# Attention loop of a gated cross-attention kernel: another order of the work on TensorE, ScalarE and VectorE

## Chip, cores and metric

One core of a Trainium2 chip. The metric is device time in microseconds (us) of one execution of the whole program, median of several runs.

## The reference, cut to what matters

Four blocks are added to x (2 x 1024 x 256) one after the other, each behind a tanh gate: a cross-attention, a routed mixture of experts, a second cross-attention, and a two-layer local transformer. The change lies in the two cross-attentions, which share their code (layer 0 and layer 1):

```python
qh = _split_heads(q @ Wq.T + bq)      # q = layernorm(x), 16 heads of 16
kh = _split_heads(k @ Wk.T + bk)      # k = v = ctx, 154 keys for each of 2 batches
vh = _split_heads(v @ Wv.T + bv)
scores = jnp.einsum('bhqd,bhkd->bhqk', qh, kh) * scale
probs = jax.nn.softmax(scores, axis=-1)
ctx = jnp.einsum('bhqk,bhkd->bhqd', probs, vh)
x = ctx.transpose(0, 2, 1, 3).reshape(q.shape[0], -1, D)
return x @ Wo.T + bo
```

Layer 1 does the same with the attention kept only for the top fifth of the queries of each head; its mask enters as one factor (the tile `kept`).

## The kernel before, in words

The program is a row of stages. Each stage is a block in which every engine has its own hand-written list of instructions, and a barrier of all engines (line 65) ends it. `project` makes queries, keys and values; `attend` (from line 585) is the loop that the change touches, and runs once for each layer.

`attend` goes over 16 tiles of 128 queries. Each engine calls its own `step(i, b)` 18 times (16 tiles and a lag of 2): in step n it works on tile n (scores), on tile n-1, called n1 (probabilities and values), and on tile n-2, called n2 (normalising and the output projection). There is no scheduler: the order within `step` is the order on the engine, and semaphores hold engines back. The work of one tile:

- POOL splits the queries into a high and a low part (`ad_q`, `ad_q1l`), lines 670 and 673.
- **Main scores**, TensorE line 699: 24 matmuls, 128 main keys of each head, four at a time in four row groups of the array, into four banks of `ad_psS`. **Rest scores**, lines 104 to 106 by way of `split_product`: the 26 remaining keys of each head, six matmuls into a fifth bank of `ad_psS`. There is one copy of `ad_psS`, so the main scores of a tile wait for the four main subtractions of the tile ahead (semaphore `s_sub`).
- VectorE: four row maxima (line 871), `normalise()` of tile n2 (lines 842 to 848), the rest maximum (877), the joint maximum (879), four subtractions into `ad_pm` (884) and one into `ad_pr` (887), then `output()` of tile n2 (855, 860, 862).
- ScalarE: exponentials in place, two for the main keys (824) and one for the rest (826).
- TensorE `weights(g)`, line 734: transposes of the probabilities into two banks of `ad_psT`; ScalarE copies each to `ad_pT` (811); TensorE `values(g)`, line 760, and the values of the rest, line 780, accumulate in `ad_psO`.
- ScalarE copies `ad_psO` to `ad_cu` (800), TensorE transposes it back into `ad_psO` (706), VectorE normalises it to `ad_cx` (842 to 848), TensorE transposes that (741, `context()`), ScalarE copies it (804), TensorE multiplies by the output weights (751, `output()`), and VectorE adds the result to x (855).

Layer 0 carries one more load: in each step a piece of the last block's weights comes from memory (`ad_raw`), ScalarE rounds it to the high part (`ad_high`, 819), POOL subtracts for the low part (682), and both are stored.

In a step n before the change, TensorE does: main scores of n, transpose of `ad_cu` (n2), rest scores of n, weights 0 and 1, values 0, weights 2, context, values 1, weights 3, values 2, weights 4, output, values 3, values of the rest. ScalarE does: `ad_cu`, five copies to `ad_pT` (with the context copy after the third), `ad_high`, then the three exponentials.

Of the kernel before, what the change touches and what calls it, by code (L numbers as in the profile page):

```python
# [23 lines left out]
ACT = mybir.ActivationFunctionType  # L24
AX = mybir.AxisListType

P = 128
B, S, D = 2, 1024, 256
T = B * S
NT = T // P  # L30
TB = S // P
# [7 lines left out]
HB = 4  # L39
NG = H // HB  # L40
# [5 lines left out]
def wait(eng, sem, value):  # L46

    if isinstance(value, int) and value <= 0:
        return
    eng.wait_ge(sem, value)  # L50
# [534 lines left out]
def attend(nc, keep, pre, layer, qT, kmain, krest, vmain, vrest, woT, gbo, kept, A, split, early):  # L585
# [3 lines left out]
    with ExitStack() as ctx:  # L589
# [3 lines left out]
        pm = c.sb("pm", [P, B, H, KMAIN])  # L593
# [4 lines left out]
        cu = c.sb("cu", [P, B, NG * P])  # L598
# [4 lines left out]
        if layer == 0:  # L603
            raw = c.sb("raw", [P, B, CHUNK])
            high = c.sb("high", [P, B, CHUNK], F32R)
# [81 lines left out]
        def _(pe):  # L687
            def step(i, b):
                n = B * i + b
                _, _, n1, have1 = lagged(i, b, 1)  # L690
                _, _, n2, have2 = lagged(i, b, 2)
                if not isinstance(i, int) or i < TB:
                    pe.wait_ge(s_q1, 2 * n + 2)
                    wait(pe, s_sub, 5 * n - 1)
                    for m in range(KC):
                        for part, (q, keys) in enumerate(((q1, kmain[0]), (q1, kmain[1]), (q1l, kmain[0]))):
                            for g in range(NG):
                                rows, heads = slice(RW * g, RW * (g + 1)), slice(2 * g, 2 * g + 2)
                                mm = pe.matmul(psS[:, g, m * 2 * KMAIN:(m + 1) * 2 * KMAIN], q[rows, b, m, :],  # L699
                                               keys[rows, b, m, heads, :].rearrange("p h k -> p (h k)"),  # L700
                                               start=(part == 0), stop=(part == 2))
                    mm.then_inc(s_s, 1)
                if have2:
                    pe.wait_ge(s_cu, n2 + 1)
                    for g in range(NG):
                        mm = pe.transpose(psO[:, g * P:(g + 1) * P], cu[:, b, g * P:(g + 1) * P], keep.ident[:])
                    mm.then_inc(s_tc, 1)
                if not isinstance(i, int) or i < TB:
                    wait(pe, s_sub, 5 * n)
                    for m in range(KC):  # L710
                        keys = [part[:, b, m].rearrange("p h w -> p (h w)") for part in krest]
                        mm = split_product(pe, psS[:, NG, :].rearrange("p (g m x) -> p m g x", m=KC, x=2 * RW)[:, m],
                                           [((q1[:, b, m, :], q1l[:, b, m, :]), keys)])
                    mm.then_inc(s_s, 1)
                a = (b - 1) % B


# [28 lines left out]
                def output():  # L746
                    pe.wait_ge(s_cte, n2 + 1)
                    if have1:
                        pe.wait_ge(s_pte, 5 * n1 + 4)
                    for k in range(KC):  # L750
                        mm = pe.matmul(psT[:, bank(6), 0:D], cxT[:, b, k, :], woT[:, k, :],
                                       start=(k == 0), stop=(k == KC - 1))
                    mm.then_inc(s_o, 1)
# [10 lines left out]
                if have1:  # L764
                    weights(0)
                    weights(1)
                    values(0)
                    weights(2)
                    if have2:
                        context()  # L770
                    values(1)
                    weights(3)
                    values(2)
                    weights(4)
                    if have2:
                        output()
                    values(3)
                    pe.wait_ge(s_pte, 5 * n1 + NG + 1)
                    for g in range(NG):
                        mm = pe.matmul(psO[:, g * P:(g + 1) * P], vrest[:, a, g].rearrange("p j w -> p (j w)"),  # L780
                                       pT[:, a, NG, g * P:(g + 1) * P], start=False, stop=(g == NG - 1),
                                       skip_group_check=True)
                    mm.then_inc(s_av, 1)
                elif have2:
                    context()
                    output()

            steps(pe, step, LAG)

        @block.scalar  # L790
        def _(act):
            act.preload_act_table(ACT.Exp)

            def step(i, b):
                n = B * i + b
                _, a, n1, have1 = lagged(i, b, 1)
                _, _, n2, have2 = lagged(i, b, 2)
                if have2:
                    act.wait_ge(s_av, n2 + 1)
                    act.activation(cu[:, b, :], psO[:, :], ACT.Identity).then_inc(s_cu, 1)  # L800

                def context():
                    act.wait_ge(s_ct, n2 + 1)
                    act.activation(cxT[:, b].rearrange("p k q -> p (k q)"), psT[:, (b + 3) % 2, 0:D],
                                   ACT.Identity).then_inc(s_cte, 1)

                if have1:
                    for g in range(NG + 1):
                        act.wait_ge(s_pt, 5 * n1 + g + 1)
                        place = g if g < 3 else g + 1  # L810
                        act.activation(pT[:, a, g, :], psT[:, (b + place) % 2, :], ACT.Identity).then_inc(s_pte, 1)  # L811
                        if have2 and g == 2:
                            context()
                elif have2:
                    context()
                if layer == 0 and (not isinstance(i, int) or i < TB):
                    act.wait_ge(s_raw[b], 16 * (i + 1))
                    wait(act, s_split[b], 32 * i)
                    act.activation(high[:, b], raw[:, b], ACT.Identity).then_inc(s_high, 1)
                if not isinstance(i, int) or i < TB:  # L820
                    for g in range(0, NG, 2):
                        act.wait_ge(s_sub, 5 * n + g + 2)
                        heads = pm[:, b, g * HB:(g + 2) * HB, :].rearrange("p h k -> p (h k)")
                        act.activation(heads, heads, ACT.Exp).then_inc(s_e, 1)
                    act.wait_ge(s_sub, 5 * n + NG + 1)
                    act.activation(pr[:, b, :, 0:KREST], pr[:, b, :, 0:KREST], ACT.Exp).then_inc(s_e, 1)

            steps(act, step, LAG)

        @block.vector  # L830
        def _(dve):
# [3 lines left out]
            def step(i, b):  # L835
# [32 lines left out]
                if live:  # L868
                    dve.wait_ge(s_s, 2 * n + 1)
                    for g in range(NG):  # L870
                        dve.tensor_reduce(mx[:, b, g * HB:(g + 1) * HB],  # L871
                                          psS[:, g, :].rearrange("p (h k) -> p h k", k=KMAIN), AX.X, ALU.max)
                    if have2:
                        normalise()
                    dve.wait_ge(s_s, 2 * n + 2)
                    rests = psS[:, NG, :].rearrange("p (h w) -> p h w", w=RW)[:, :, 0:KREST]
                    dve.tensor_reduce(mr[:, b, :], rests, AX.X, ALU.max).then_inc(s_mx, 1)
# [1735 lines left out]
```

## Time and profile before

| | |
|---|---|
| median of 3 runs | 1975.06 us (1974.61 to 1978.74) |
| the profiled execution | 1977.68 us, span of its instructions 1976.0 us |
| busy, share of the span | PE 1607.5 us (81%), VectorE 1194.9 (60%), ScalarE 878.1 (44%), GpSimd 911.5 (46%) |
| attention loop of layer 0 | first scores at 64.10 us, last output at 240.67 us |
| attention loop of layer 1 | first scores at 1028.30 us, last output at 1202.66 us |

The span runs from the first to the last instruction; the execution's own time is 1.68 us longer. A timeline row gives the start, the duration, the engine and the line of an instruction (or of several that follow each other on their engine), and in brackets how long the engine had stood idle before it and for whom. A later row's start minus an earlier one's is the pitch from one to the other. A matmul's duration is its latency, and neighbours overlap, so on TensorE pitches are read, not durations.

### The profile page before, as it was taken

The numbers are of one execution on the slowest core, as the hardware profiler recorded it, in microseconds if no ns is written. First come the engines' busy times: TensorE is split into PE (matmuls) and PEld (weight loads), VectorE is DVE, ScalarE is ACT, GpSimd is POOL, SyncE is SP. The second block draws the span as 40 slices with busy tenths as digits, with TensorE's granted clock in tenths as the row PEclk, the third lists the DMA queues.
The fourth block names the chain that finished last, engine by engine and source line by source line (L and its number), as shares of the span: only waits on it lengthen the run. The fifth ranks groups of instructions, "written<-read, shape, count | busy, mean of one in ns | idle before, by whom it ended". The sixth has DMA issues, their size and how long they took to land. (4 is left out here: it accounts for less than half of the span.)

```text
span 1976.0 us, 35269 instructions
## 1 busy us (share of the span) xinstructions
PE 1607.5 (81%) x11180; PEld 1219.4 (62%) x11181; DVE 1194.9 (60%) x3305; ACT 878.1 (44%) x2065; POOL 911.5 (46%) x918
## 2 busy tenths in 40 slices
PE   3788786799999999905418885799999989999985
PEld 2566543577777777602106664688888778888874
DVE  6577568433333333378677774677777767777752
ACT  1466531233333333301205552566666656666651
POOL 4233242477677777504011114656545546556530
PEclk8899998899999999957759996899999999999998
DMA  2233222266665547381010003000000220000001
GB/s 76 99 125 125 91 89 65 64 199 210 211 212 183 175 145 251 121 341 33 0 71 20 1 2 98 1 1 1 1 1 6 82 79 16 1 1 1 1 1 43
DMA packets 84961, 160.45 MB, mean 81 GB/s; under 512 B 19372, under 2 KB 61408, under 8 KB 81760
## 3 DMA queue, kind: packets, MB, share of 16 engines
q1 hardware_dynamic: 66016, 103.69, 16.0%
q0 software_dynamic: 18816, 55.07, 8.5%
q8 instruction: 76, 1.25, 0.3%
q14 instruction: 53, 0.43, 0.1%
HBM read 115.81 MB, written 42.81 MB: 80 GB/s over the span
## 5 line engine op out<-in xcount | busy, mean ns | idle before, releaser
L1587 PE MATMUL ex_psG<-dp_wgu,ex_xT 128*128 x672 | 244.2, 486 | 0.2
L1630 DVE TENSOR_TENSOR ex_hd<-ex_sg,ex_psG 128x176 f32<-128x176 f32 x168 | 56.8, 338 | 279.3 <-ACT ex_sg L1617 279.3
L2027 POOL TENSOR_TENSOR tl_ta<-tl_ta,tl_tb 128x512 f32<-128x512 f32 x64 | 84.6, 1323 | 286.3 <-DVE tl_tb L2379 286.3
L1560 POOL DMA_INDIRECT moe_outs<-ex_yo,ex_idxs x168 | 165.9, 987 | 88.2 <-issue 53.7
L1554 POOL DMA_INDIRECT ex_xg<-moe_rows,ex_idxb x168 | 163.2, 971 | 52.1 <-issue 45.1
L1593 PE MATMUL ex_psD<-dp_wd,ex_hT 128*128 x672 | 172.6, 379 | 0.6 <-ACT ex_hT L1612 0.6
L2267 ACT ACTIVATE tf_pm<-tf_pm,tl_nb,tl_rqk 128x256 f32<-128x256 f32 x256 | 151.0, 594 | 9.8 <-DVE tl_nb L2410 9.3
L1593 PEld LDWEIGHTS ex_psD<-dp_wd,ex_hT 128*128 128x128 f32 x672 | 127.6, 190 | 44.8 <-issue 0.8
L1587 PEld LDWEIGHTS ex_psG<-dp_wgu,ex_xT 128*128 128x128 f32 x672 | 114.3, 190 | 64.0 <-issue 14.6
L811 ACT ACTIVATE ad_pT<-ad_psT 128x512 f32<-128x512 f32 x160 | 92.2, 596 | 120.9 <-PE ad_psT L734 120.9
L2021 POOL TENSOR_TENSOR tf_pm<-tf_pm,tl_ri 128x1024 f32<-128x1024 f32 x64 | 126.1, 1990 | 3.9 <-DVE tl_ri L2417 3.9
L1607 ACT ACTIVATE ex_xT<-ex_psX 128x256 f32<-128x256 f32 x168 | 64.4, 383 | 137.2 <-PE ex_psX L1574 134.3
L1617 ACT ACTIVATE ex_sg<-ex_psG 128x176 f32<-128x176 f32 x168 | 53.3, 317 | 160.4 <-PE ex_psG L1587 160.4
L871 DVE TENSOR_REDUCE ad_mx<-ad_psS 128x4 f32<-128x512 f32 x128 | 79.5, 683 | 69.9 <-PE ad_psS L699 69.9
L677 POOL TENSOR_TENSOR ad_xb<-keep_x_sb,at_gbo 128x256 f32<-128x256 f32 x32 | 23.3, 727 | 212.9 <-DVE keep_x_sb L855 212.9
L104 PE MATMUL tl_psS<-tl_hnT,tf_w_hi 128*128 128x256 f32 (+1 forms) x384 | 113.1, 295 | 2.6 <-DVE tl_hnTl L2455 2.6
L2042 POOL TENSOR_TENSOR tl_rqk<-tl_sc,keep_minus_half 128x8 f32<-128x8 f32 x64 | 107.8, 1684 | 6.3 <-DVE tl_sc L2447 5.5
L106 PE MATMUL tl_psS<-tl_hnT,tf_w_lo 128*128 128x256 f32 (+1 forms) x384 | 110.1, 287 | 0.0
L105 PE MATMUL tl_psS<-tl_hnTl,tf_w_hi 128*128 128x256 f32 (+1 forms) x384 | 109.7, 286 | 0.0
L104 PE MATMUL tl_psA<-ea_wqkv_hi,tl_hT 128*128 128x512 f32 x192 | 84.7, 441 | 16.5 <-POOL tl_xm L2008 6.5
L2403 DVE CUSTOM_DVE_ANT_0 tf_pm<-tl_psS,tf_mask 128x256 f32<-128x256 f32 x256 | 93.0, 419 | 6.7 <-PE tl_psS L2187 6.4
L2127 PE MATMUL tl_psE<-tf_w,tf_hid 128*128 128x256 f32 (+1 forms) x384 | 95.0, 392 | 1.1 <-DVE tf_hid L2393 1.1
(365 smaller groups left out, 4407.2 us busy)
## 6 DMA issues: line engine op xcount, KB each, us to landing
dp_wgu<-L_ffn_guT SPq DMA_DIRECT2D x64, 352.0 KB
co_a<-moe_outs SPq DMA_DIRECT2D x16, 1024.0 KB
dp_wd<-L_ffn_dT SPq DMA_DIRECT2D x64, 176.0 KB
ad_raw<-tf_split SPq DMA_DIRECT2D x16, 426.5 KB
tfw_hi<-ad_high SPq DMA_DIRECT2D x16, 426.5 KB, 2.5
tfw_lo<-ad_low SPq DMA_DIRECT2D x16, 426.5 KB, 2.9
ea_wqkv_hi<-tfw_hi SPq DMA_DIRECT2D x2, 1536.0 KB, 6.4
ea_wqkv_lo<-tfw_lo SPq DMA_DIRECT2D x2, 1536.0 KB, 9.3
```

The lines of the kernel that those rows point to most:

```text
L104: pe.matmul(out, ah, bh, start=(first and n == 0), stop=False)
L105: pe.matmul(out, ah, bl, start=False, stop=False)
L106: mm = pe.matmul(out, al, bh, start=False, stop=(last and n == len(parts) - 1))
L1554: pool.indirect_dma_start(out=xg[:, t.s, :], out_offset=None, in_=dp.rows, in_offset=bass.IndirectOffsetOnAxis(ap=idxb[:, t.s:t.s + 1], ax ...
L1560: pool.indirect_dma_start(out=dp.outs, out_offset=bass.IndirectOffsetOnAxis(ap=idxs[:, u.s:u.s + 1], axis=0), in_=yo[:, u.s, :], in_offset ...
L1587: mm = pe.matmul(psG[:, a.par, 0:2 * EI], xT[:, a.par, k, :], wgu[:, bass.ds(expert_a % RING, 1), k, :], start=(k == 0), stop=(k == KC - 1))
L1593: mm = pe.matmul(psD[:, d.par, 0:D], hT[:, d.par, k, :], wd[:, bass.ds(expert_d % RING, 1), k, :], start=(k == 0), stop=(k == 1))
L2021: pool.tensor_tensor(pm[:, p.s % 2, heads, :], pm[:, p.s % 2, heads, :], ri[:, p.s % 2, heads, None].to_broadcast([P, IC, 2 * P]), ALU.mul ...
L2042: pool.tensor_tensor(rqk[:, a.s % 2, heads], sc[:, heads], keep.power[:, 0:HEADS], ALU.pow).then_inc(s_rq, 1)
L2127: mm = pe.matmul(psE[:, t * D:(t + 1) * D], hid[0:n, k, t * P:(t + 1) * P], tf.w2[0:n, k, :], start=(k == 0), stop=(k == FC - 1))
L2267: ins = act.activation(pm[:, t.s % 2, s, :], pm[:, t.s % 2, s, :], ACT.Exp, bias=nb[:, s:s + 1], scale=rqk[:, t.s % 2, HEADS + s:HEADS + s ...
L2403: ins = dve.tensor_tensor_reduce(pm[:, a.s % 2, s, :], scores_of(s), mask, 1.0, 3 * MASKED, ALU.add, ALU.max, mx[:, s:s + 1])
```

## The change

TensorE (the row after `+`/`-` in the diff): the main scores become a function, `scores(n)`. Tile n+1's main scores are issued in step n, between `output()` and `values(3)`; tiles 0 and 1 get theirs in step 0. A step then begins with the rest scores of n, and the transpose of `ad_cu` comes behind them. ScalarE: `ad_high` moves in front of the copies to `ad_pT`, and the first exponential of tile n between the fourth and the fifth copy. VectorE: `normalise()` moves in front of the fourth row maximum. No instruction of these three engines is added or taken away; GpSimd's and the DMA queues' lists stay as they are.

```diff
@@ -689,7 +689,9 @@
                 n = B * i + b
                 _, _, n1, have1 = lagged(i, b, 1)
                 _, _, n2, have2 = lagged(i, b, 2)
-                if not isinstance(i, int) or i < TB:
+
+                def scores(n):
+                    b = n % B
                     pe.wait_ge(s_q1, 2 * n + 2)
                     wait(pe, s_sub, 5 * n - 1)
                     for m in range(KC):
@@ -700,18 +702,21 @@
                                                keys[rows, b, m, heads, :].rearrange("p h k -> p (h k)"),
                                                start=(part == 0), stop=(part == 2))
                     mm.then_inc(s_s, 1)
-                if have2:
-                    pe.wait_ge(s_cu, n2 + 1)
-                    for g in range(NG):
-                        mm = pe.transpose(psO[:, g * P:(g + 1) * P], cu[:, b, g * P:(g + 1) * P], keep.ident[:])
-                    mm.then_inc(s_tc, 1)
-                if not isinstance(i, int) or i < TB:
+
+                if n == 0:
+                    scores(0)
+                if i < TB:
                     wait(pe, s_sub, 5 * n)
                     for m in range(KC):
                         keys = [part[:, b, m].rearrange("p h w -> p (h w)") for part in krest]
                         mm = split_product(pe, psS[:, NG, :].rearrange("p (g m x) -> p m g x", m=KC, x=2 * RW)[:, m],
                                            [((q1[:, b, m, :], q1l[:, b, m, :]), keys)])
                     mm.then_inc(s_s, 1)
+                if have2:
+                    pe.wait_ge(s_cu, n2 + 1)
+                    for g in range(NG):
+                        mm = pe.transpose(psO[:, g * P:(g + 1) * P], cu[:, b, g * P:(g + 1) * P], keep.ident[:])
+                    mm.then_inc(s_tc, 1)
                 a = (b - 1) % B
 
 
@@ -774,6 +779,8 @@
                     weights(4)
                     if have2:
                         output()
+                    if n + 1 < NT:
+                        scores(n + 1)
                     values(3)
                     pe.wait_ge(s_pte, 5 * n1 + NG + 1)
                     for g in range(NG):
@@ -784,6 +791,8 @@
                 elif have2:
                     context()
                     output()
+                if n == 0:
+                    scores(1)
 
             steps(pe, step, LAG)
 
@@ -804,6 +813,17 @@
                     act.activation(cxT[:, b].rearrange("p k q -> p (k q)"), psT[:, (b + 3) % 2, 0:D],
                                    ACT.Identity).then_inc(s_cte, 1)
 
+                live = i < TB
+                if layer == 0 and live:
+                    act.wait_ge(s_raw[b], 16 * (i + 1))
+                    wait(act, s_split[b], 32 * i)
+                    act.activation(high[:, b], raw[:, b], ACT.Identity).then_inc(s_high, 1)
+
+                def exponentials(g):
+                    act.wait_ge(s_sub, 5 * n + g + 2)
+                    heads = pm[:, b, g * HB:(g + 2) * HB, :].rearrange("p h k -> p (h k)")
+                    act.activation(heads, heads, ACT.Exp).then_inc(s_e, 1)
+
                 if have1:
                     for g in range(NG + 1):
                         act.wait_ge(s_pt, 5 * n1 + g + 1)
@@ -811,17 +831,14 @@
                         act.activation(pT[:, a, g, :], psT[:, (b + place) % 2, :], ACT.Identity).then_inc(s_pte, 1)
                         if have2 and g == 2:
                             context()
+                        if live and g == 3:
+                            exponentials(0)
                 elif have2:
                     context()
-                if layer == 0 and (not isinstance(i, int) or i < TB):
-                    act.wait_ge(s_raw[b], 16 * (i + 1))
-                    wait(act, s_split[b], 32 * i)
-                    act.activation(high[:, b], raw[:, b], ACT.Identity).then_inc(s_high, 1)
-                if not isinstance(i, int) or i < TB:
-                    for g in range(0, NG, 2):
-                        act.wait_ge(s_sub, 5 * n + g + 2)
-                        heads = pm[:, b, g * HB:(g + 2) * HB, :].rearrange("p h k -> p (h k)")
-                        act.activation(heads, heads, ACT.Exp).then_inc(s_e, 1)
+                if live:
+                    if not have1:
+                        exponentials(0)
+                    exponentials(2)
                     act.wait_ge(s_sub, 5 * n + NG + 1)
                     act.activation(pr[:, b, :, 0:KREST], pr[:, b, :, 0:KREST], ACT.Exp).then_inc(s_e, 1)
 
@@ -870,8 +887,8 @@
                     for g in range(NG):
                         dve.tensor_reduce(mx[:, b, g * HB:(g + 1) * HB],
                                           psS[:, g, :].rearrange("p (h k) -> p h k", k=KMAIN), AX.X, ALU.max)
-                    if have2:
-                        normalise()
+                        if have2 and g == 2:
+                            normalise()
                     dve.wait_ge(s_s, 2 * n + 2)
                     rests = psS[:, NG, :].rearrange("p (h w) -> p h w", w=RW)[:, :, 0:KREST]
                     dve.tensor_reduce(mr[:, b, :], rests, AX.X, ALU.max).then_inc(s_mx, 1)
```

TensorE, one tile of layer 0 in the middle of the loop, before, from the transposes of `ad_pr` (weights 4) on:

```order
L734 MATMUL ad_psT<-keep_ident,ad_pr 128x128 x4
L751 MATMUL ad_psT<-at_woT,ad_cxT 128x256 x2
L760 MATMUL ad_psO<-ad_pT,at_vmain 32x128 x4
L780 MATMUL ad_psO<-ad_pT,at_vrest 128x128 x4
L699 MATMUL ad_psS<-at_kmain,ad_q 128x256 x4
L699 MATMUL ad_psS<-at_kmainl,ad_q 128x256 x4
L699 MATMUL ad_psS<-at_kmain,ad_q1l 128x256 x4
```

The same place in the changed kernel (lines 701, 718, 739, 756, 765 and 787 are 699, 706, 734, 751, 760 and 780 of before):

```order
L739 MATMUL ad_psT<-keep_ident,ad_pr 128x128 x4
L756 MATMUL ad_psT<-at_woT,ad_cxT 128x256 x2
L701 MATMUL ad_psS<-at_kmain,ad_q 128x256 x4
L701 MATMUL ad_psS<-at_kmainl,ad_q 128x256 x4
L701 MATMUL ad_psS<-at_kmain,ad_q1l 128x256 x4
```

```order
L765 MATMUL ad_psO<-ad_pT,at_vmain 32x128 x4
L787 MATMUL ad_psO<-ad_pT,at_vrest 128x128 x4
L104 MATMUL ad_psS<-at_krest,ad_q 128x4x64
L105 MATMUL ad_psS<-at_krestl,ad_q 128x4x64
L106 MATMUL ad_psS<-at_krest,ad_q1l 128x4x64
```

The second piece follows the first (three repeated rows of the main scores and three of the rest scores are not shown). The main scores, which stood behind the values of the rest, now stand in front of the last `values`; behind the values of the rest come the rest scores, and then the transposes of `ad_cu` (line 718).

ScalarE, one tile of layer 0, before:

```order
L800 ACTIVATE ad_cu<-ad_psO 128x512
L811 ACTIVATE ad_pT<-ad_psT 128x512 x3
L804 ACTIVATE ad_cxT<-ad_psT 128x256
L811 ACTIVATE ad_pT<-ad_psT 128x512 x2
L819 ACTIVATE ad_high<-ad_raw 128x853
L824 ACTIVATE ad_pm<-ad_pm 128x1024 x2
L826 ACTIVATE ad_pr<-ad_pr 128x16x26
```

and in the changed kernel:

```order
L809 ACTIVATE ad_cu<-ad_psO 128x512
L820 ACTIVATE ad_high<-ad_raw 128x853
L831 ACTIVATE ad_pT<-ad_psT 128x512 x3
L813 ACTIVATE ad_cxT<-ad_psT 128x256
L831 ACTIVATE ad_pT<-ad_psT 128x512
L825 ACTIVATE ad_pm<-ad_pm 128x1024
L831 ACTIVATE ad_pT<-ad_psT 128x512
L825 ACTIVATE ad_pm<-ad_pm 128x1024
L843 ACTIVATE ad_pr<-ad_pr 128x16x26
```

`ad_high` went to second place, and one exponential stands in front of the last copy to `ad_pT`.

VectorE, one tile of layer 0, in the changed kernel; before, the four maxima stood together and the reciprocal and `ad_cx` behind them:

```order
L888 TENSOR_REDUCE ad_mx<-ad_psS 128x4 x3
L859 RECIPROCAL ad_rc<-ad_psO 128x16
L865 TENSOR_TENSOR ad_cx<-ad_psO,ad_rc 128x256
L888 TENSOR_REDUCE ad_mx<-ad_psS 128x4
L894 TENSOR_REDUCE ad_mr<-ad_psS 128x16
L896 TENSOR_TENSOR ad_mx<-ad_mx,ad_mr 128x16
L901 TENSOR_TENSOR ad_pm<-ad_psS,ad_mx 128x512 x4
```

The reciprocal and `ad_cx` moved up by one maximum.

## Rows read from the trace of the kernel before

**Rows 1.** Timeline of one tile of layer 0, TensorE; columns as told above.

```profile
144.23 0.39 PE L699 MATMUL ad_psS<-at_kmain,ad_q 32*128 32x256 f32 x4
...
144.92 0.29 PE L699 MATMUL ad_psS<-at_kmain,ad_q1l 32*128 32x256 f32 x4
...
146.23 0.66 PE L706 MATMUL ad_psO<-keep_ident,ad_cu 128*128 128x128 f32 x4 [1.01 <-ACT ad_cu L800]
...
146.64 0.36 PE L104 MATMUL ad_psS<-at_krest,ad_q 128*128 128x256 f32 x1
...
147.44 1.03 PE L734 MATMUL ad_psT<-keep_ident,ad_pm 128*128 128x128 f32 x8
...
148.81 0.42 PE L760 MATMUL ad_psO<-ad_pT,at_vmain 128*32 128x128 f32 x8 [0.34 <-ACT ad_pT L811]
...
152.01 1.10 PE L751 MATMUL ad_psT<-at_woT,ad_cxT 128*128 128x256 f32 x4
...
153.05 0.42 PE L760 MATMUL ad_psO<-ad_pT,at_vmain 128*32 128x128 f32 x8
...
153.40 1.16 PE L780 MATMUL ad_psO<-ad_pT,at_vrest 128*128 128x128 f32 x8
...
154.49 0.39 PE L699 MATMUL ad_psS<-at_kmain,ad_q 32*128 32x256 f32 x4
```

**Rows 2.** Timeline, the same stretch, ScalarE.

```profile
145.59 0.58 ACT L800 ACTIVATE ad_cu<-ad_psO 128x512 f32<-128x512 f32 x1
...
148.07 1.09 ACT L811 ACTIVATE ad_pT<-ad_psT 128x512 f32<-128x512 f32 x2 [1.90 <-PE ad_psT L734]
...
151.27 0.60 ACT L811 ACTIVATE ad_pT<-ad_psT 128x512 f32<-128x512 f32 x1 [0.54 <-PE ad_psT L734]
...
152.71 0.91 ACT L819 ACTIVATE ad_high<-ad_raw 128x853 fp32r<-128x853 f32 x1
...
153.51 1.99 ACT L824 ACTIVATE ad_pm<-ad_pm 128x1024 f32<-128x1024 f32 x2
```

**Rows 3.** Timeline, the same stretch, VectorE and GpSimd.

```profile
145.26 2.48 DVE L871 TENSOR_REDUCE ad_mx<-ad_psS 128x4 f32<-128x512 f32 x4 [1.41 <-PE ad_psS L699]
...
146.71 0.73 POOL L673 TENSOR_TENSOR ad_q1l<-at_qT,ad_q 128x256 fp32r<-128x256 f32 x1
...
149.11 2.48 DVE L884 TENSOR_TENSOR ad_pm<-ad_psS,ad_mx 128x512 f32<-128x512 f32 x4
...
153.16 0.48 DVE L855 SCALAR_TENSOR_TENSOR keep_x_sb<-ad_psT,keep_gates,ad_xb 128x256 f32<-128x256 f32 x1 [1.06 <-PE ad_psT L751]
```

**Rows 4.** Timeline, layer 0, TensorE at the first tiles and at the last.

```profile
79.72 0.66 PE L734 MATMUL ad_psT<-keep_ident,ad_pr 128*128 128x128 f32 x4
...
92.95 0.39 PE L699 MATMUL ad_psS<-at_kmain,ad_q 32*128 32x256 f32 x4
...
216.05 0.39 PE L699 MATMUL ad_psS<-at_kmain,ad_q 32*128 32x256 f32 x4
...
228.30 0.66 PE L706 MATMUL ad_psO<-keep_ident,ad_cu 128*128 128x128 f32 x4 [1.92 <-ACT ad_cu L800]
...
228.79 1.04 PE L734 MATMUL ad_psT<-keep_ident,ad_pm 128*128 128x128 f32 x8
```

**Rows 5.** Timeline, layer 1, TensorE at the first tiles, mid-way, and last.

```profile
1044.40 0.66 PE L734 MATMUL ad_psT<-keep_ident,ad_pr 128*128 128x128 f32 x4
...
1056.92 0.39 PE L699 MATMUL ad_psS<-at_kmain,ad_q 32*128 32x256 f32 x4
...
1111.71 0.43 PE L760 MATMUL ad_psO<-ad_pT,at_vmain 128*32 128x128 f32 x8 [0.96 <-DVE ad_cx L848]
...
1177.87 0.39 PE L699 MATMUL ad_psS<-at_kmain,ad_q 32*128 32x256 f32 x4
...
1189.13 0.66 PE L706 MATMUL ad_psO<-keep_ident,ad_cu 128*128 128x128 f32 x4 [1.12 <-ACT ad_cu L800]
```

**Rows 6.** Tile ad_raw: who ended its engines' idle time, us, times.

```profile
  DMA ad_raw<-tf_split: 2.1, 1
```

## The prediction, as it was put on record

> **What bounds the kernel now.** The change lies in the two attention loops alone, and a barrier ends each, so a microsecond saved in a loop comes off the time. I read the timeline of one tile of layer 0 first, engine by engine; the reader is to see that no engine is busy all the time, and that a ring of waits goes round all of them. Main scores start at 144.23 and again at 154.49 [rows 1]; from the first and last of twelve such laps the lap is (216.05 - 92.95) / 12 = 10.26 us [rows 4]. ScalarE ends its list of a tile with the exponentials, then copies `ad_cu` at 145.59 [rows 2]; TensorE has stood 1.01 us for that copy [rows 1] although the values that it copies were there long before, because `ad_high` (0.80 from 152.71 to 153.51) and the exponentials stand in front of it. Behind it everything waits in turn: ScalarE 1.90 us for the first transposes [rows 2], VectorE 1.41 us for main scores and 1.06 us for the output [rows 3]. So in layer 0 the ring is ScalarE's list plus TensorE's answer to it. Layer 1 has no `ad_high`; its lap is (1177.87 - 1056.92) / 12 = 10.08 us, and there TensorE stands 0.96 us in front of `values(0)` for `ad_cx`, since VectorE normalises only after four maxima [rows 5].
>
> **The change, part by part.** Nothing is added, so each term is a place in the order.
>
> *TensorE.* In the new order a lap is this sum of pitches, each from a place where the same two things follow each other or where the first is followed by as much:
> - main scores to values 3: the last group of four starts 0.69 after the first (144.23 to 144.92), one group more is 0.12, and I add 0.12 for the change of the array's division: 0.93. This pair stands nowhere in the trace. Below: 0.75, with nearly no gap. Above: 1.03, the pitch at which VectorE finds all scores written (144.23 to 145.26), that is, with the array emptied first [rows 1, 3]. I take the value between, nearer to the upper row.
> - values 3 to values of the rest: 0.35 (153.05 to 153.40).
> - values of the rest to rest scores: 1.09 (153.40 to 154.49, where main scores follow now).
> - rest scores to the transposes of `ad_cu`: 0.80 (146.64 to 147.44, where other transposes follow now).
> - those transposes to weights 0: 0.49 (228.30 to 228.79, a step without scores) [rows 4].
> - weights 0 to values 0: 1.37 (147.44 to 148.81), which keeps the wait of 0.34 for ScalarE.
> - values 0 to output: 3.20 (148.81 to 152.01).
> - output to main scores: 1.04 (152.01 to 153.05, where values 3 follow now).
>
> All others are [rows 1]. The sum is **9.27 us**. The wait of 1.01 for the copy is gone because the copy now runs beside the rest scores: from the start of the values of the rest it needs 1.16 (their length) and then 0.64 (145.59 to 146.23), 1.80 together, against 1.09 + 0.80 = 1.89 on TensorE [rows 1, 2]. That cover is thin: ScalarE later by 0.1 shows at once.
>
> The Trainium skill, "TensorEngine Tiling (Array Packing)", Key Properties, says that a change of the tiling mode drains the array. By that rule the first pitch is the upper one and the lap 9.37, some 2.6 us more over both loops; the same rule speaks for the change in that out to scores, scores to values 3, values 3 to rest values are three mode changes where four stood.
>
> *ScalarE.* Does its list fit? The fourth copy to `ad_pT` starts 2.46 after values 0 (148.81 to 151.27); it takes 0.60, and behind it stand an exponential 1.00 (half of 1.99), the last copy 0.60, and the second exponential with the rest's, 1.34 (from 153.51 to the next `ad_cu`, at 145.59 + 10.26, is 2.34 for all three). So the last copy ends 4.66 after values 0, and values of the rest start 3.20 + 1.04 + 0.93 + 0.35 = 5.52 after: 0.86 to spare. `ad_cu` could start 6.00 after values 0, and its data come at 5.52 + 1.16 = 6.68: 0.68 to spare. `ad_high` now stands ahead of the first copy of a tile: `ad_cu` 0.58 and `ad_high` 0.91 end 3.93 after main scores, and the first copy's data come 0.63 after weights 0 (147.44 to 148.07), at 0.93 + 0.35 + 1.89 + 0.49 + 0.63 = 4.29. So it costs nothing, hidden by TensorE's transposes; without that cover it would cost 0.8 a lap, in layer 0 only [rows 1, 2].
>
> *VectorE.* The transposes of `ad_cu` end 3.17 + 0.66 = 3.83 after main scores. Three maxima (3 x 0.62, from 1.03 on) are done by 2.9, so VectorE now stands about 0.9 for them. From the start of the maxima to the first subtraction it needs 3.85 without a wait (145.26 to 149.11); 1.86 of it lies ahead of the wait, 1.99 behind, then 2.48 of subtractions: done at 8.30, and the next main scores start at 9.27. 0.97 to spare in layer 0, less one small operation in layer 1 [rows 1, 3]. Normalising goes on at 3.83 and `ad_cx` is there before values 0 at 5.03, so layer 1's wait of 0.96 goes too. The output's addition comes 1.15 after output (152.01 to 153.16), 0.11 after scores, and runs until VectorE's next maxima are due.
>
> *GpSimd and the queues.* Their lists stay. The split queries are ready at 146.71 + 0.73 and used at 154.49, 7.05 later [rows 1, 3]; a lap shorter by one leaves most of that.
>
> *The sum.* Twelve laps: layer 0 saves 12 x (10.258 - 9.27) = 11.9 us, layer 1 12 x (10.079 - 9.27) = 9.7. The start: main scores of tile 2 now follow weights 4 of the first tile by 0.49, and one lap with some 0.4 for ScalarE's list (the first lap has no output to cover it) brings tile 3's: 79.72 + 0.49 + 9.27 + 0.4 = 89.9 instead of 92.95, 3.1 saved; layer 1 by the same sum 1044.40 + 10.16 = 1054.6 instead of 1056.92, 2.4 saved. The end: from the last main scores to the transposes at 228.30 and 1189.13 it takes 12.25 and 11.26 now. Changed, no scores follow output, ScalarE's list decides: 3.17 + 0.49 + 1.37 + 2.46, then 3.54 and 0.64, 11.67; 0.6 saved in layer 0, 0.4 lost in layer 1 [rows 4, 5]. In all 15.6 + 11.7 = **27 us**. From the profiled execution's 1977.68 that gives 1950.7; the median of the runs lies 2.6 below that execution, so I put the median at **1948**.
>
> **The rivals.**
> - *The array pays more for the new neighbours.* If it empties at this change and loads weights only afterwards, the pair costs 1.03 + 0.35, and the thin cover of the `ad_cu` copy goes: lap 9.7 to 9.8. Over 26 laps (24, and the first of each loop) the gain is 27 - 26 x 0.5 = 14 us: 1961. For it: the pair is not in the trace. Against: values 3 to the values of the rest is such a change too, and the whole pitch there is 0.35 [rows 1].
> - *The splitting of weights decides layer 0.* `ad_high` now stands ahead of the copies, so a late piece from memory would hold the whole lap. Then only layer 1 gains: 1975 - 12 = 1963. Against: ScalarE waited for a piece once in 16 [rows 6], and `ad_high` moves by less than the rest of the ring.
> - *VectorE becomes the ring, and it is slower.* Main scores now stand in front of values 3, so if the fourth subtraction is late, the values of the rest, `ad_cu`, its transposes and `normalise`, which now stands amid the maxima that lead to the next subtractions, all are late: a ring of 8.30 us by the rows. It takes over from 0.97 more, and is slower than before from 1.96 more in layer 0 and some 1.6 in layer 1, for instance if the stretch from scores to `ad_cu` takes 5.2 instead of 3.2. At a lap of 10.6 the 24 laps cost 24 x 0.43 = 10, less 5 kept at the start and end: 1980. Against: every operation in that ring has its row, and two reasons would have to meet.
> - *TensorE is quicker than I sum it.* With no wait at values 0 and no gap at the pair the lap is 8.8: 26 x 0.45 = 12 more: 1936.
> - *The order does nothing*, because something that I do not see ends the loops: 1975. Against: the idle times in the rows lie on the ring.
>
> **How the numbers follow.** A difference under about 0.2% (4 us) can't be told from none here. Forecast 0.73, whose own range is 1942 to 1953 (lap 9.09 to 9.37 over 26 laps, -5 to +3, and 2 us for the spread of executions); dearer pair 0.11; split 0.03; quicker TensorE 0.06; no change 0.03; slower VectorE ring 0.04. Faster: 0.73 + 0.11 + 0.03 + 0.06 = 0.93; same 0.03; slower 0.04. The range reaches into the two neighbours: 1940 to 1957.
>
> **What would show it.** In the changed profile: laps of about 9.3 in both layers, no wait of TensorE for `ad_cu` above 0.2, `ad_high` ending before the first copy's data, VectorE standing 0.9 for the transposes of `ad_cu` amid its maxima, values 3 within 1.0 of main scores. Wrong: main scores that wait for VectorE's subtraction (the VectorE ring), ScalarE waiting for `ad_raw`, or a lap above 9.6.

## The result and the profile after

The changed kernel takes 1947.20 us (median of 4 runs, 1945.67 to 1949.49) where the kernel before, timed beside it, takes 1974.84 (4 runs, 1973.74 to 1978.74): a ratio of 0.9858, 95% interval 0.984 to 0.9875, so 27.6 us are saved. The profiled execution took 1949.49 us with a span of 1947.8, against 1977.68 and 1976.0 before. The busy times of the page hardly moved:

```profile
PE 1607.8 (83%) x11180; PEld 1219.5 (63%) x11181; DVE 1196.1 (61%) x3305; ACT 878.4 (45%) x2065; POOL 911.6 (47%) x918
```

First the laps, from the timeline of the changed kernel, TensorE, at the main scores of tile 3, of the last tile, and at the transposes of `ad_cu` in the step behind that; layer 0, then layer 1 (the rows of before are [rows 4, 5]).

```profile
90.95 0.39 PE L701 MATMUL ad_psS<-at_kmain,ad_q 32*128 32x256 f32 x4
...
201.56 0.39 PE L701 MATMUL ad_psS<-at_kmain,ad_q 32*128 32x256 f32 x4
...
212.98 0.66 PE L718 MATMUL ad_psO<-keep_ident,ad_cu 128*128 128x128 f32 x4 [0.69 <-ACT ad_cu L809]
...
1039.32 0.39 PE L701 MATMUL ad_psS<-at_kmain,ad_q 32*128 32x256 f32 x4
...
1149.92 0.39 PE L701 MATMUL ad_psS<-at_kmain,ad_q 32*128 32x256 f32 x4
...
1161.34 0.66 PE L718 MATMUL ad_psO<-keep_ident,ad_cu 128*128 128x128 f32 x4 [0.69 <-ACT ad_cu L809]
```

Twelve laps lie between tile 3 and tile 15: (201.56 - 90.95) / 12 = 9.22 us in layer 0 and (1149.92 - 1039.32) / 12 = 9.22 in layer 1, where 10.26 and 10.08 stood. Both layers now have the same lap, so what decides it can have nothing to do with `ad_high`, which layer 1 does not have.

Next, one such lap of layer 0: the rows of TensorE, ScalarE and VectorE that the readings below need, in the order of their start (PEld is TensorE loading weights).

```profile
137.04 0.39 PE L701 MATMUL ad_psS<-at_kmain,ad_q 32*128 32x256 f32 x4
...
137.74 0.28 PE L701 MATMUL ad_psS<-at_kmain,ad_q1l 32*128 32x256 f32 x4
...
137.95 0.43 PE L765 MATMUL ad_psO<-ad_pT,at_vmain 128*32 128x128 f32 x8
138.08 1.89 DVE L888 TENSOR_REDUCE ad_mx<-ad_psS 128x4 f32<-128x512 f32 x3
...
138.31 1.16 PE L787 MATMUL ad_psO<-ad_pT,at_vrest 128*128 128x128 f32 x8
...
139.22 0.36 PE L104 MATMUL ad_psS<-at_krest,ad_q 128*128 128x256 f32 x1
...
139.50 0.60 ACT L809 ACTIVATE ad_cu<-ad_psO 128x512 f32<-128x512 f32 x1 [0.82 <-PE ad_psO L787]
...
140.00 0.91 ACT L820 ACTIVATE ad_high<-ad_raw 128x853 fp32r<-128x853 f32 x1
140.15 0.42 PEld L718 LDWEIGHTS ad_psO<-keep_ident,ad_cu 128*128 128x128 f32 x4 [0.18 <-ACT ad_cu L809]
140.16 0.66 PE L718 MATMUL ad_psO<-keep_ident,ad_cu 128*128 128x128 f32 x4
...
140.65 1.04 PE L739 MATMUL ad_psT<-keep_ident,ad_pm 128*128 128x128 f32 x8
140.85 0.26 DVE L859 RECIPROCAL ad_rc<-ad_psO 128x16 f32<-128x16 f32 x1 [0.88 <-PE ad_psO L718]
...
141.28 1.09 ACT L831 ACTIVATE ad_pT<-ad_psT 128x512 f32<-128x512 f32 x2 [0.38 <-PE ad_psT L739]
...
142.03 0.43 PE L765 MATMUL ad_psO<-ad_pT,at_vmain 128*32 128x128 f32 x8 [0.34 <-ACT ad_pT L831]
...
142.91 2.48 DVE L901 TENSOR_TENSOR ad_pm<-ad_psS,ad_mx 128x512 f32<-128x512 f32 x4
...
144.98 1.05 ACT L825 ACTIVATE ad_pm<-ad_pm 128x1024 f32<-128x1024 f32 x1
...
145.22 1.10 PE L756 MATMUL ad_psT<-at_woT,ad_cxT 128*128 128x256 f32 x4
...
145.92 0.59 ACT L831 ACTIVATE ad_pT<-ad_psT 128x512 f32<-128x512 f32 x1
...
146.26 0.39 PE L701 MATMUL ad_psS<-at_kmain,ad_q 32*128 32x256 f32 x4
```

Read TensorE downwards: main scores 137.04, values 3 at 137.95, values of the rest 138.31, rest scores 139.22, transposes of `ad_cu` 140.16, weights 0 at 140.65, values 0 at 142.03, output 145.22, main scores again 146.26. The pitches are 0.91 + 0.36 + 0.91 + 0.94 + 0.49 + 1.38 + 3.19 + 1.04 = 9.22. ScalarE stands idle 0.82 in front of `ad_cu` (139.50) for its data, its `ad_high` is over (140.91) before the first copy's data (141.28), and its first exponential runs at 144.98, between the last two copies. VectorE stands 0.88 amid its maxima for the transposes of `ad_cu` (140.85).

The waits of the changed kernel's layer 0 between 100 and 190 us (engine, line, what it waited for: total, times, longest) hold no wait of TensorE's main scores for VectorE's subtraction. In front of the transposes of `ad_cu` the weight load still waits 0.2 a lap and the matmul no longer does; before, it was 1.22 on the weight load of the same tile and 1.01 on its matmul [rows 1]:

```profile
DVE ad_rc L859 <- PE ad_psO L718: 8.9, 10, 0.9
...
PEld ad_psO L718 <- ACT ad_cu L809: 1.8, 10, 0.2
```

Where the 28.2 us between the two profiled executions come from, by the same marks in both (first main scores, those of tile 3, those of tile 15, transposes in the step behind):

| us saved | layer 0 | layer 1 |
|---|---|---|
| first main scores to those of tile 3 | 28.85 - 25.49 = 3.4 | 28.62 - 25.89 = 2.7 |
| twelve laps | 12.5 | 10.35 |
| last main scores to the transposes | 12.25 - 11.42 = 0.8 | 11.26 - 11.42 = -0.2 |
| behind the transposes | 0 | 13.53 - 12.57 = 1.0 |

That is 30.6; 2.4 went the other way outside the loops (1.36 of it ahead of the first main scores, at 65.46 instead of 64.10). That 1.36 differs from execution to execution and is no effect of the order: of the kernels below, whose work ahead of the loop is the same, E1 and E8 begin at 63.9 and 64.0, E5 and E7 at 65.3 and 65.8. The 1.0 behind the last transposes lies in the last output's four matmuls, with the same work on TensorE ahead of them, and the granted clock differs there. By the table of windows (length; busy time of TensorE, its weight loads, VectorE, ScalarE and GpSimd with counts; granted clock; DMA share; GB/s), before and then after:

```profile
1198.00:1200.00 2.00, 0.54 (x3) 0.20 (x2) 0.86 (x3) 0.38 (x1) 0.00 (x0) 0.85 0.00 0
1200.00:1203.00 3.00, 2.07 (x4) 1.17 (x4) 0.86 (x3) 0.00 (x0) 0.00 (x0) 0.50 0.00 0
```

```profile
1170.20:1172.20 2.00, 0.53 (x3) 0.20 (x2) 0.86 (x3) 0.38 (x1) 0.00 (x0) 1.00 0.00 0
1172.00:1174.00 2.00, 1.13 (x4) 0.68 (x4) 0.61 (x3) 0.17 (x1) 0.00 (x0) 1.00 0.00 0
```

Before, those four ran at a granted clock of 0.50, the 1.2 GHz level, and took 2.07; after, at 1.00, the 2.4 GHz level, 1.13. TensorE was busy 0.54 and 0.53 of the 2.00 us ahead of them. It is not bound to the old order: E5 below has the changed order on TensorE, and at the end of its layer 0 the same four matmuls took 1.96 us at a granted clock of 0.53, where the changed kernel took 1.13. Why the clock fell in one execution and not in the other is not settled, and the prediction has no term for it.

### The profile page after: what moved, and what is told of

The parts are those of the page before. It is cut to its first block and busy times, and to the rows that moved or that the text cites. A ratio compares the mean times of both kernels' runs of the same rounds, so it can differ in the third digit from the quotient of the medians.

```text
span 1947.8 us, 35269 instructions
## 1 busy us (share of the span) xinstructions
PE 1607.8 (83%) x11180; PEld 1219.5 (63%) x11181; DVE 1196.1 (61%) x3305; ACT 878.4 (45%) x2065; POOL 911.6 (47%) x918
## 5 line engine op out<-in xcount | busy, mean ns | idle before, releaser
L1604 PEld LDWEIGHTS ex_psG<-dp_wgu,ex_xT 128*128 128x128 f32 x672 | 114.5, 190 | 63.9 <-issue 14.1
```

What stands on the lines that cost most here:

```text
L1604: mm = pe.matmul(psG[:, a.par, 0:2 * EI], xT[:, a.par, k, :], wgu[:, bass.ds(expert_a % RING, 1), k, :], start=(k == 0), stop=(k == KC - 1))
```

## Experiments

Every kernel was timed four or five times beside the kernel before: E1 to E4 in one series (before: 1975.15 us), E5 to E8 in another (before: 1976.56 us). Diffs are against the changed kernel. Laps are counted from tile 3 to tile 15 as above, layer 0 / layer 1.

**E1: TensorE's part alone.** ScalarE and VectorE keep the order of before.

```diff
-                live = i < TB
-                if layer == 0 and live:
...
-                        if live and g == 3:
-                            exponentials(0)
...
+                if layer == 0 and (not isinstance(i, int) or i < TB):
+                    act.wait_ge(s_raw[b], 16 * (i + 1))
...
+                    for g in range(0, NG, 2):
...
-                        if have2 and g == 2:
-                            normalise()
+                    if have2:
+                        normalise()
```

> Only TensorE's part of the change; ScalarE and VectorE as before. Theory (the ring of pitches): layer 1's lap 9.22 us as in the full change, since there ScalarE's old list is short enough; layer 0's lap 9.54, since there ScalarE's old list decides (last copy starts 3.40 after values 0, then 0.50, ad_high 0.80, exponentials 2.34, the ad_cu copy 0.64, transposes to values 0 1.86). Time about 1952, some 4 to 5 us above the full change. Rival (ScalarE's order is what made the gain): laps of 10.0 or more, 1970 or above.

Measured: 1953.66 us, ratio 0.9892 (0.9877 to 0.9907); laps 9.54 / 9.22. ScalarE's rows, and TensorE's transposes at the end:

```profile
146.85 0.60 ACT L820 ACTIVATE ad_pT<-ad_psT 128x512 f32<-128x512 f32 x1 [0.34 <-PE ad_psT L739]
147.34 0.91 ACT L828 ACTIVATE ad_high<-ad_raw 128x853 fp32r<-128x853 f32 x1
...
148.15 1.99 ACT L833 ACTIVATE ad_pm<-ad_pm 128x1024 f32<-128x1024 f32 x2
...
150.04 0.55 ACT L835 ACTIVATE ad_pr<-ad_pr 128x416 f32<-128x416 f32 x1
...
150.48 0.59 ACT L809 ACTIVATE ad_cu<-ad_psO 128x512 f32<-128x512 f32 x1
...
151.12 0.66 PE L718 MATMUL ad_psO<-keep_ident,ad_cu 128*128 128x128 f32 x4 [0.30 <-ACT ad_cu L809]
```

From the last copy at 146.85 on, ScalarE has no gap: `ad_high`, three exponentials, `ad_cu`. TensorE waits 0.30 in front of its transposes, and the lap is 9.22 + 0.32. In layer 1, without `ad_high`, the lap is that of the full change. There ScalarE even has time to spare without any move of its exponentials, by the waits of layer 1 (1050 to 1140 us):

```profile
ACT ad_cu L809 <- PE ad_psO L787: 3.6, 10, 0.4
```

So TensorE's part alone brings 21.5 of the 27.6 us. What is missing is 6.5 us to the changed kernel, where 4 to 5 were expected; E3 tells where they lie.

**E2: TensorE's and ScalarE's part, VectorE as before.**

```diff
-                        if have2 and g == 2:
-                            normalise()
+                    if have2:
+                        normalise()
```

> TensorE's and ScalarE's parts, VectorE normalises behind four maxima as before. Theory: laps 9.22 in both layers, 1947, since VectorE waits for the transposes of ad_cu at that place anyway (0.9 us at the third maximum, then 0.3 at the fourth). Rival (the place of normalise carries layer 1's gain): layer 1's lap 0.6 longer, 1955.

Measured: 1946.8 us, ratio 0.9851 (0.9838 to 0.9865); laps 9.22 / 9.22. The waits of its layer 0 show what VectorE's part did:

```profile
DVE ad_rc L859 <- PE ad_psO L718: 2.9, 10, 0.3
```

With `normalise()` behind the fourth maximum VectorE still stands 0.3 a lap for the same transposes; in front of it, 0.9. The work was moved into a wait, and beside TensorE's part the move is worth nothing.

**E3: TensorE's and VectorE's part, ScalarE as before.**

```diff
-                live = i < TB
-                if layer == 0 and live:
...
-                        if live and g == 3:
-                            exponentials(0)
...
+                if layer == 0 and (not isinstance(i, int) or i < TB):
+                    act.wait_ge(s_raw[b], 16 * (i + 1))
```

> TensorE's and VectorE's parts, ScalarE as before. Theory: as with TensorE's part alone, laps 9.54 and 9.22, 1952. Rival (the three parts need each other): laps near 10, 1965 or above.

Measured: 1953.82 us, ratio 0.9894 (0.9878 to 0.9909); laps 9.54 / 9.22, E1's. So ScalarE's part is the other 7 us (1953.82 against E2's 1946.8 in the same series). By the marks of the table above, E3 against E2, 3.8 us are layer 0's twelve laps, 3.2 its start and end, and 0.9 the start and end of layer 1 (together 7.9 between the two profiled executions): most of it lies in layer 0, but only half in the laps.

**E4: ScalarE's and VectorE's part, TensorE as before.**

```diff
-                def scores(n):
-                    b = n % B
+                if not isinstance(i, int) or i < TB:
...
+                if have2:
+                    pe.wait_ge(s_cu, n2 + 1)
...
-                    if n + 1 < NT:
-                        scores(n + 1)
```

> ScalarE's and VectorE's parts, TensorE as before. Theory: the ring from main scores over three maxima and normalise to values 0 decides: layer 0 9.54, layer 1 9.75 (one small operation more), so 13.6 us of gain, 1961. Rival (nothing is gained without TensorE's order): 1975.

Measured: 1953.45 us, ratio 0.9896 (0.988 to 0.9911); laps 9.27 / 9.48. This is a miss by 0.27 us a lap in both layers. The ring is the expected one, by the waits of layer 1 (1060 to 1150 us), where values 0 wait for `ad_cx`:

```profile
PE ad_psO L760 <- DVE ad_cx L856: 6.4, 10, 0.7
```

and by the timeline of layer 0:

```profile
142.35 0.43 PE L760 MATMUL ad_psO<-ad_pT,at_vmain 128*32 128x128 f32 x8 [0.43 <-DVE ad_cx L856]
...
144.81 0.60 ACT L822 ACTIVATE ad_pT<-ad_psT 128x512 f32<-128x512 f32 x1 [0.53 <-PE ad_psT L734]
...
145.30 1.05 ACT L816 ACTIVATE ad_pm<-ad_pm 128x1024 f32<-128x1024 f32 x1
...
146.24 0.59 ACT L822 ACTIVATE ad_pT<-ad_psT 128x512 f32<-128x512 f32 x1
...
146.94 1.16 PE L780 MATMUL ad_psO<-ad_pT,at_vrest 128*128 128x128 f32 x8
```

ScalarE's chain inside it was summed too long. By the durations that the prediction uses, the last copy would end 2.46 + 0.60 + 1.00 + 0.60 = 4.66 after values 0. The rows show pitches that are 0.11 shorter than the durations: the copy of 0.60 is followed 0.49 later (144.81 to 145.30), the exponential of 1.05 by the last copy 0.94 later (145.30 to 146.24). So the last copy ends 4.48 after values 0 (146.24 + 0.59 = 146.83), and the values of the rest follow 4.59 after values 0. That accounts for 0.18 of the 0.27; the rest is not traced to a term. The Trainium skill, "ScalarE: Activation LUTs", in the section "What ACT_TABLE_LOAD costs", states that ScalarE instructions in direct succession overlap by about 93 ns. These rows come near that, at 0.11 us.

E1 and E4 save 21.5 and 21.7 us, each nearly four fifths of what both parts save together: either one opens the ring, and the parts cannot be added.

**E5: only the first exponential moved on ScalarE, `ad_high` back behind the copies.**

```diff
-                if layer == 0 and live:
-                    act.wait_ge(s_raw[b], 16 * (i + 1))
...
                     context()
+                if layer == 0 and live:
+                    act.wait_ge(s_raw[b], 16 * (i + 1))
```

> The full change, but ad_high back in its old place behind the last copy to ad_pT (the exponential stays moved). Theory: ScalarE is then free for the ad_cu copy 6.6 to 6.7 us after values 0 and that copy's data come at 6.68, so layer 0's lap is 9.2 to 9.3 and the time 1947 to 1949. Rival (moving ad_high by itself is worth its 0.80 in each lap of layer 0): 1957.

Measured: 1948.0 us, ratio 0.9856 (0.9841 to 0.9871); laps 9.22 / 9.22. Moving `ad_high` is worth nothing in the laps once one exponential has left the end of the list. The reverse, `ad_high` moved and the exponentials left at the end, was not run. But E1's layer 1, whose list has no `ad_high` and keeps the exponentials at the end, has the lap of 9.22 too, with 0.4 to spare; so either of the two moves is probably enough.

**E6: the transposes of `ad_cu` in front of the rest scores again, all else as changed.**

```diff
+                if have2:
+                    pe.wait_ge(s_cu, n2 + 1)
...
                 if i < TB:
                     wait(pe, s_sub, 5 * n)
...
-                if have2:
-                    pe.wait_ge(s_cu, n2 + 1)
```

> The full change, but in TensorE's step the transposes of ad_cu stand in front of the rest scores again. Theory (the rest scores cover the ad_cu copy): TensorE waits for the copy 0.9 us and makes the rest scores afterwards, so each lap is 0.7 longer, 9.9 in both layers, and the time is about 1966. Rival (only the place of the main scores matters): 1947.

Measured: 1964.43 us, ratio 0.9942 (0.9929 to 0.9956); laps 9.93 / 9.93, 0.71 more. The waits of layer 0 (100 to 190 us) show the price of the lost cover on the transposes' matmul, and the timeline what sets it:

```profile
PE ad_psO L711 <- ACT ad_cu L809: 6.2, 9, 0.7
...
142.43 1.16 PE L787 MATMUL ad_psO<-ad_pT,at_vrest 128*128 128x128 f32 x8
...
144.28 0.66 PE L711 MATMUL ad_psO<-keep_ident,ad_cu 128*128 128x128 f32 x4 [0.69 <-ACT ad_cu L809]
```

From the values of the rest to the transposes it is 1.85 (142.43 to 144.28) with nothing of TensorE between, and 1.85 in the changed kernel (138.31 to 140.16) with the rest scores between. So in both it is the `ad_cu` copy that decides when the transposes start, and in front of them the rest scores cost nothing. In this ring the place of six short matmuls, in front of the wait instead of behind it, is worth 16 us (against E5's 1948.0 in the same series).

**E7: more work in front of that wait.** Weights 0 go ahead of the transposes of `ad_cu`, weights 1 and 2 ahead of values 0.

```diff
-                if have2:
+                def unnormalised():
...
                     weights(0)
+                    if have2:
+                        unnormalised()
                     weights(1)
-                    values(0)
                     weights(2)
+                    values(0)
```

> The full change, and weights 0 in front of the transposes of ad_cu, weights 1 and 2 behind them and in front of values 0; VectorE normalises behind three maxima. Theory: TensorE's own lap falls to about 8.45, and VectorE's ring (transposes of ad_cu at 3.4 after main scores, 0.66, 1.99 of work, 2.48 of subtractions) is then the longer one, 8.55 in layer 0 and 8.75 in layer 1: 1932. Rival (TensorE's waits only move): 1947.

Measured: 1933.4 us, ratio 0.9785 (0.9772 to 0.9798); laps 8.74 / 8.95, some 0.2 above what I had put. The waits of layer 1 (1030 to 1130 us) show the ring:

```profile
DVE ad_rc L862 <- PE ad_psO L718: 11.7, 11, 1.1
...
PE ad_psS L701 <- DVE ad_pm L904: 3.3, 11, 0.3
```

VectorE stands 1.1 a lap for the transposes, which now come later, with one maximum still to do behind them, and main scores wait 0.3 for its subtraction. That is the prediction's VectorE ring, which the change itself does not reach. In layer 0 one lap from 125.54 to 134.28 is 3.42 to the transposes, 0.63 to the reciprocal, 2.06 to the first subtraction, 2.48 of subtractions, and 0.15 from their end to the next main scores: 8.74. My sum had no term for that last 0.15, and 1.99 for the 2.06.

**E8: E7 with `normalise()` behind the fourth maximum,** so that VectorE has work while it would stand. 

```diff
                     weights(0)
+                    if have2:
+                        unnormalised()
                     weights(1)
-                    values(0)
                     weights(2)
+                    values(0)
...
-                        if have2 and g == 2:
-                            normalise()
+                    if have2:
+                        normalise()
```

> As the kernel before this one, but VectorE normalises behind four maxima. Theory: one maximum less behind the wait takes 0.6 off VectorE's ring, so TensorE's order decides, 8.45 in both layers: 1928. Rival (VectorE's place costs nothing here either, as in the run with TensorE's and ScalarE's parts): the same as the kernel before this one.

Measured: 1927.21 us, ratio 0.9754 (0.974 to 0.9767), 49 us below the kernel before and 21 below E5, which has the change's time, in the same series; laps 8.60 / 8.58. It is the fastest version of this study. The timeline of layer 0:

```profile
140.01 0.39 PE L701 MATMUL ad_psS<-at_kmain,ad_q 32*128 32x256 f32 x4
...
141.27 1.16 PE L789 MATMUL ad_psO<-ad_pT,at_vrest 128*128 128x128 f32 x8
...
142.47 0.60 ACT L812 ACTIVATE ad_cu<-ad_psO 128x512 f32<-128x512 f32 x1 [0.82 <-PE ad_psO L789]
...
142.99 0.60 PE L739 MATMUL ad_psT<-keep_ident,ad_pm 128*128 128x128 f32 x4
...
143.42 0.60 PE L718 MATMUL ad_psO<-keep_ident,ad_cu 128*128 128x128 f32 x4
...
143.86 1.27 PE L739 MATMUL ad_psT<-keep_ident,ad_pm 128*128 128x128 f32 x8
...
144.06 0.26 DVE L862 RECIPROCAL ad_rc<-ad_psO 128x16 f32<-128x16 f32 x1 [0.53 <-PE ad_psO L718]
...
145.06 0.43 PE L765 MATMUL ad_psO<-ad_pT,at_vmain 128*32 128x128 f32 x8
...
148.61 0.39 PE L701 MATMUL ad_psS<-at_kmain,ad_q 32*128 32x256 f32 x4
```

`ad_cu` still comes 1.20 behind the values of the rest (142.47), but TensorE spends the time on weights 0 (142.99) and issues the transposes at 143.42 without a wait. The lap misses my figure by 0.15: from weights 1 (143.86) to values 0 (145.06) it takes 1.20, and TensorE waits in that stretch. In layer 0 weights 2 reuse a bank that ScalarE's first copy has to leave, and that copy starts only when `ad_high` is over (143.77). In layer 1, with a lap of 8.58, the weight load of values 0 waits 0.3 for `ad_cx`. VectorE's wait for the transposes is 0.53. The part of the change that was worth nothing (E2) costs here: with weights ahead, `normalise()` belongs behind the last maximum.

## Why the prediction was right, and where it was wrong, point by point

- **The ring and the laps.** The lap was put at 9.27 and is 9.22 in both layers; 27 us were forecast for laps, starts and ends together, and 29.6 were saved there (12.5 + 10.35 for laps where 11.9 + 9.7 stood, 3.4 + 2.7 for starts where 3.1 + 2.4 stood, 0.8 - 0.2 for ends where 0.6 - 0.4 stood). The 2.4 lost outside the loops and the 1.0 gained with the clock, neither of them forecast, brought the profiles' difference to 28.2. So the ring is right, but that the time comes within 1 us of 1948 is in part luck. (By its own terms, 1948 - 5 - 2, the narrow range begins at 1941, not 1942.)
- **The pair that no row showed,** main scores to values 3: put at 0.93 between 0.75 and 1.03, measured 0.91. The dearer pair (1961) is out. From the last group it is 0.21 (137.74 to 137.95) where the next group would follow in 0.12: a price of 0.09 shows. VectorE starts on the scores 1.04 after the first of them (137.04 to 138.08), 0.13 later than values 3 do. The Trainium skill, "TensorEngine Tiling (Array Packing)", Key Properties, has the array drained at such a change. With the drain counted up to VectorE's start, as the prediction counts it, the pair would be 1.04, which is too dear; how much of the 1.04 is the way to VectorE no row separates, so the rows do not settle whether the array was emptied.
- **The step that failed** is the one on what decides between the values of the rest and the transposes of `ad_cu`. I had TensorE decide it with 1.09 + 0.80 = 1.89, and ScalarE's copy hidden beside it with 1.80. It is the other way round. The values of the rest to the rest scores take 0.91, not 1.09: the row that I took the 1.09 from was followed by main scores in row groups, and here both use the full array. That this is the reason is likely but not tested by itself. TensorE would be through in 0.91 + 0.80 = 1.71; the copy starts 1.19 behind the values of the rest and the transposes follow 0.66 later, 1.85, and TensorE waits for it. E6 shows that it is the copy that decides, with the same 1.85 and nothing of TensorE between. By luck the sum is off by only 0.04 (1.85 for 1.89), but what it teaches is not the same: the cover was not thin but short, and ScalarE's copy lies on the ring. E7 and E8 follow from that, and from my 1.89 I should have had no reason to look for them.
- **ScalarE's list fits:** put at 0.68 to spare in front of `ad_cu`, measured 0.82; the difference is about the overlap of neighbours that E4 showed. `ad_high` ahead of the copies costs nothing, as put, but E5 shows that, with the exponential moved, it brings nothing either. ScalarE's part is worth some 7 us (E3 against E2), 0.9 of it in layer 1, and the exponential alone is enough for it; by E1's layer 1 `ad_high` alone might be, too.
- **VectorE:** the wait amid the maxima was put at 0.9 and is 0.88; its fourth subtraction ends at 142.91 + 2.48 = 145.39, 0.87 ahead of the next main scores (146.26), where I had 0.97. Beside TensorE's part, its part of the change is worth nothing (E2); what it carries in E4 no run separates. That `ad_cx` earlier takes away layer 1's wait of 0.96 was put down to VectorE's move; in E1 and E2 the lap of layer 1 is 9.22 without the move, so TensorE's order alone removes it.
- **The splitting of weights** did not decide: TensorE's laps are alike in both layers, a piece from memory was waited for once again (2.0 us in all, as in [rows 6]), and E5 with `ad_high` elsewhere takes the same time.
- **Rivals.** VectorE's ring is real, but it decides only in E7's order, at laps of 8.74 and 8.95. A quicker TensorE (1936) did not come: the wait of 0.34 at values 0 stayed (142.03), the pair has its price, and the `ad_cu` copy holds the transposes. With more work in front of that last wait E8 goes below that figure. A dead change (1975) is out by 27.6 us.

## What to carry to other kernels

Where every engine has its own list and a ring of waits goes round them, look at each wait on the ring for work on the same list that needs nothing from it, and put that in front: six short matmuls were worth 0.71 us a lap (E6), weights 0 and 2 another 0.6 (E8). When two works run side by side and one is to cover the other, take each pitch from a pair of the same two neighbours, or treat the cover as open when they differ by less than a changed neighbour costs (here 0.18). Moves that all open the same ring do not add up (21.5 and 21.7 of 27.6 us each alone), so try each alone before keeping all.

## What the runs showed of the hardware that was not expected

- The pitch from one group of matmuls to the next depends on the next one: the same values of the rest take 1.09 us until main scores in row groups start [rows 1], and 0.91 until rest scores on the full array do (138.31 to 139.22). How the next group divides the array is the difference that the rows show; no run isolates it.
- ScalarE's rows overlap where nothing is waited for: an instruction starts 0.11 us before the recorded end of the one ahead of it (0.60 to 0.49, 1.05 to 0.94 in E4), so a chain summed from durations comes out too long.
- The same four matmuls at the end of layer 1 took 2.07 us at a granted clock of 0.50 and 1.13 at 1.00, with the same work ahead of them. At the end of layer 0 they took 1.96 in E5 and 1.13 in the changed kernel, with the same order on TensorE; what decides it stays open.
